# Input copied into one result array that both scatter rounds add to; one load per group in the last stage

**Profile.** How to read it: one execution, slowest core, us unless ns; L and a number is a source line. 1 busy time by engine, 2 the same in 40 slices (tenths; PEclk the granted TensorE clock), 3 DMA queues, 4 the chain that set the end, 5 groups by cost and what they waited for, 6 DMA issues and landing times. The chain is left out here.

```text
span 803.5 us, 16628 instructions
## 1 busy us (share of the span) xinstructions
PE 716.3 (89%) x5389; PEld 603.8 (75%) x5389; DVE 497.5 (62%) x1150; ACT 406.5 (51%) x912; POOL 480.4 (60%) x555
## 2 busy tenths in 40 slices
PE   6889879969999998999998886998998995999994
PEld 3666646659997998898886665998776775999894
DVE  5888857798649469866799402332997003665663
ACT  4777657657579539850254543320454553333331
POOL 3005777397788788101377775440477775687885
PEclk9999989989999999999699999998899998999998
DMA  9503653203222530000466665000266756799996
GB/s 289 199 27 94 179 184 131 86 16 107 93 86 82 164 108 2 2 2 14 118 189 185 199 201 151 1 0 1 80 180 180 213 166 223 236 305 314 308 312 211
DMA packets 90750, 113.24 MB, mean 141 GB/s; under 512 B 8908, under 2 KB 79160, under 8 KB 90424
## 3 DMA queue, kind: packets, MB, share of 16 engines
q1 hardware_dynamic: 76856, 74.43, 31.6%
q0 software_dynamic: 13824, 37.91, 13.1%
HBM read 59.71 MB, written 52.59 MB: 140 GB/s over the span
## 5 line engine op out<-in xcount | busy, mean ns | idle before, releaser
L868 POOL DMA_INDIRECT ys<-xs x144 | 149.6, 1039 | 77.7 <-ACT xs L980 43.6
L1801 PE MATMUL pYb<-we_sb,xsT 128*128 x576 | 148.8, 399 | 7.8 <-issue 5.6
L723 POOL DMA_INDIRECT rows<-ring,place x128 | 126.6, 989 | 43.7 <-issue 41.5
L1801 PEld LDWEIGHTS pYb<-we_sb,xsT 128*128 128x128 f32 x576 | 102.1, 194 | 37.1 <-issue 26.3
L980 ACT ACTIVATE xs<-pYb,xs 128x256 f32<-128x256 f32 x144 | 60.5, 472 | 91.2 <-PE pYb L1801 90.4
L1623 PE MATMUL qb<-wq,qx 128*128 128x392 f32 x256 | 92.6, 512 | 8.2 <-DVE qkv L1231 8.2
L1433 DVE SCALAR_TENSOR_TENSOR Vr<-bank,twoI 128x512 f16<-128x512 f32 x123 | 75.1, 680 | 12.8 <-PE bank L1755 11.6
L1623 PEld LDWEIGHTS qb<-wq,qx 128*128 128x128 f32 x256 | 48.5, 197 | 43.6 <-issue 13.6
L980 ACT ACTIVATE xsT<-pYb 128x512 f32<-128x512 f32 x72 | 43.0, 598 | 53.8 <-PE pYb L1789 53.7
L980 ACT ACTIVATE Xr<-bank 128x512 f16<-128x512 f32 x100 | 56.4, 604 | 15.9 <-PE bank L1734 13.9
L1721 PE MATMUL bank<-Xr,Sr 128*128 128x128 f16 x492 | 52.0, 229 | 5.5 <-ACT Xr L980 2.0
(11 more groups left out here) (246 smaller groups left out, 1645.0 us busy)
## 6 DMA issues: line engine op xcount, KB each, us to landing
xs<-rows SPq DMA_DIRECT2D x144, 129.0 KB, 2.7
yin<-ys SPq DMA_DIRECT2D x32, 512.0 KB, 5.7
ring<-in_x SPq DMA_DIRECT2D x16, 512.0 KB, 8.7
xin<-in_x SPq DMA_DIRECT2D x16, 512.0 KB, 6.5
out<-obuf SPq DMA_DIRECT2D x16, 512.0 KB, 3.4
v_dram<-qkv SPq DMA_DIRECT2D x16, 256.0 KB, 2.6
vin<-v_dram SPq DMA_DIRECT2D x16, 256.0 KB, 6.3
ys<-xs POOLq DMA_INDIRECT x144
```

The source lines that it names most:

```text
L723: gp.indirect_dma_start(rows[r], bass.IndirectOffsetOnAxis(ap=place[:, q, r, t:t + 1], axis=0), ring[q % 3][:, t, columns(r)], None).then_ ...
L868: gp.indirect_dma_start(ys[r], bass.IndirectOffsetOnAxis(ap=xs[slot][:, t, id_of(r)].bitcast(I32), axis=0), xs[slot][:, t, x_of(r)], None) ...
L1801: ins = mm(pYs[n % 2][:, t], xsT[n % 2][:, t, c], we_sb[:, c, bass.ds(at, D)], start=(c == 0), stop=(c == DC - 1))
```

**Starting point.**

| what | value |
|---|---|
| time, median of 3 (lowest, highest) | 803.7 us (798.46, 806.9) |
| profiled execution, its time and span | 805.21 us, 803.5 us |
| busy share of the span: PE, DVE, ACT, POOL | 89%, 62%, 51%, 60% |
| scatters of the first round (GpSimd) | 395.3 us to 492 us |
| scatters of the second round (GpSimd) | to 667 us |
| last stage: first load issued, last sum begun | 668.54 us, 798.83 us |
| one transfer of `yin` (512 KB), issue to landing | 5.7 us |
| one transfer of `out` (512 KB), issue to landing | 3.4 us |

**Reference program.**

```python
xn = layernorm(x)
# attention, H = 128, one step per token, state A (inverse) and M per batch
u = k / (norm(k) + 1e-6);  Au = A @ u
denom = 1 + u @ Au
A = A - outer(Au, Au) / denom
M = M + outer(v, (k @ q) * Au / denom)
attn = (M @ q) @ Wo.T + bo
# experts
gate = softmax(xn @ Wg + bg); keep the top 2 of 8, renormalised
ffn = sum over kept e of gate[e] * (xn @ We[e].T + be[e])
out = x + attn + ffn
```

**Modification.** One result array `ys` takes the place of two. SyncE copies the input into it, DRAM to DRAM, after its last store of V, in the time of the inverses. The scatters of both rounds carry an add, so each row lands as stored row plus new row; the first waits for the copy. In the last stage one array is loaded per group, GpSimd makes no sums, and VectorE adds the loaded tile itself to the projected attention.

```diff
-    ys = [nc.dram_tensor(f"ys{r}", [N + 2 * SPARE * P, D], F32, kind="Internal").ap() for r in range(RANKS)]
+    ys = nc.dram_tensor("ys", [N + 2 * SPARE * P, D], F32, kind="Internal").ap()
...
+            for b in range(B):
+                sp.dma_start(ys[b * T:(b + 1) * T, :].rearrange("(p n) d -> p (n d)", p=P),
+                             x[b].rearrange("(p n) d -> p (n d)", p=P)).then_inc(x_copied, 16)
             sp.wait_ge(spare_ready, 1)
...
             def load_in(k, par):
-                for r in range(RANKS):
-                    sp.dma_start(yin[r][par][:], ys_v[r][k]).then_inc(in_loaded[par], 16)
-                sp.dma_start(xin[par][:], x_v[k]).then_inc(in_loaded[par], 16)
+                sp.dma_start(yin[par][:], ys_v[k]).then_inc(in_loaded[par], 16)
...
                     gp.indirect_dma_start(
-                        ys[r], bass.IndirectOffsetOnAxis(ap=xs[slot][:, t, id_of(r)].bitcast(I32), axis=0),
-                        xs[slot][:, t, x_of(r)], None).then_inc(ys_sent[slot], 16)
+                        ys, bass.IndirectOffsetOnAxis(ap=xs[slot][:, t, id_of(r)].bitcast(I32), axis=0),
+                        xs[slot][:, t, x_of(r)], None, compute_op=ALU.add).then_inc(ys_sent[slot], 16)
...
+                if j == 0:
+                    pool.wait_ge(x_copied, 16 * B)
                 for n in range(j * PAIRS, (j + 1) * PAIRS):
                     send_back(n)
...
-            def add_in(k, par, i):
-                pool.wait_ge(in_loaded[par], i * 48 + 48)
-                st.done(gp.tensor_tensor(yin[0][par][:], yin[0][par][:], yin[1][par][:], ALU.add))
-                st.wait()
-                gp.tensor_tensor(xin[par][:], xin[par][:], yin[0][par][:], ALU.add).then_inc(in_summed, 1)
...
             def finish(k, par, i):
                 dve.wait_ge(out_full, k + 1)
-                dve.wait_ge(in_summed, k + 1)
+                dve.wait_ge(in_loaded[par], i * 16 + 16)
                 if not isinstance(i, int) or i:
                     dve.wait_ge(out_stored[par], i * 16)
-                v.tensor_tensor(obuf[par][:], pOut[:], xin[par][:], ALU.add).then_inc(out_ready, 1)
+                v.tensor_tensor(obuf[par][:], pOut[:], yin[par][:], ALU.add).then_inc(out_ready, 1)
```

More of the change, by code:

```diff
@@ L121, in build @@
     out_v = out.rearrange("b (k p) d -> k p b d", p=P)
-    ys = [nc.dram_tensor(f"ys{r}", [N + 2 * SPARE * P, D], F32, kind="Internal").ap() for r in range(RANKS)]
-    ys_v = [t[0:N, :].rearrange("(b k p) d -> k p b d", p=P, b=B) for t in ys]
+    ys = nc.dram_tensor("ys", [N + 2 * SPARE * P, D], F32, kind="Internal").ap()
+    ys_v = ys[0:N, :].rearrange("(b k p) d -> k p b d", p=P, b=B)
     rows = [nc.dram_tensor(f"rows{r}", [E * CAP + SPARE * P, ROW], F32, kind="Internal").ap() for r in range(RANKS)]
@@ L433, in build @@
             O_lo = sb("O_lo", [P, B, P], F32R)
-            xin = [sb(f"xin{i}", [P, B, D]) for i in range(2)]
-            yin = [[sb(f"yin{r}_{i}", [P, B, D]) for i in range(2)] for r in range(RANKS)]
+            yin = [sb(f"yin{i}", [P, B, D]) for i in range(2)]
             vin = [sb(f"vin{i}", [P, B, H]) for i in range(2)]
@@ L534, in build @@
         v_loaded = [sem(f"v_loaded{i}") for i in range(2)]
-        in_summed = sem("in_summed")
+        x_copied = sem("x_copied")
         out_ready = sem("out_ready")
@@ L968, in _ @@
                 stage_gates(k + 1)
-                add_in(k, par, k // 2)
                 pool.wait_ge(gates_staged, k + 2)
-                pool.wait_ge(in_summed, k + 1)
             stage_gates(K - 1)
-            for k in (K - 2, K - 1):
-                add_in(k, k % 2, K // 2 - 1)
         @block.scalar
```

**Outcome.** Change in run time: +9.4%.

The kernel after takes 878.81 us (877.12 to 879.7) against 802.98 us (798.46 to 806.9): a ratio of 1.0942 with a 95% interval of 1.0905 to 1.0978. The kernel is 9.4% slower, where a gain of about 1% was forecast. The profiled execution has a span of 875.4 us, against 803.5 us before.

What follows compares the result with a forecast made beforehand. The prediction took GpSimd's scatters to pace the expert rounds and TensorE's own work to bound the last stage after the change; 803.7 - 9.5 + 1 = 795.2 us, predicted as 795 us, range 785 to 834.

Steps and rivals of the forecast that it cites:

- The step that failed: Expert rounds: adding lifts the DMA share from 0.60 to about 0.9, fitting GpSimd's pace if issue stays at 1 us.
- case for the other side: Expert rounds: each adding scatter holds GpSimd or its queue 0.25 us longer, 36 us in all, giving 830 us.
- The pacing: Expert rounds: GpSimd sets the pace with 144 scatters at 1039 ns and some 0.3 us between them.
- The DMA load: Expert rounds: each scatter's 0.37 us of all 16 DMA engines doubles, because an add also reads the stored row.
- The last stage: Last stage: fewer loads, no GpSimd sums and shorter V scaling leave TensorE's own work, a gain of about 9.5 us.
- The copy of the input: Inverses: 8 MB read and written within over 150 us of half-idle DMA, given no cost.
- The later landing: End of both expert rounds: adding scatters land later, given 1 us in total.

**Why the prediction was wrong.**

The measured time, 878.81 us, comes mainly from one thing: a scatter that adds occupies GpSimd for 1.548 us, where one that stores takes 0.960 us, and GpSimd issues 144 of them back to back in two rounds that it paces. That adds 144 x 0.588 = 84.7 us. With the add taken out of the scatters and everything else of the change left in, the kernel took 791.41 us, 1.5% under the kernel before (ratio 0.985, interval 0.9822 to 0.9878).

- **The step that failed** is the one that priced the adding scatter by its load on the DMA engines, which "just fits GpSimd's pace if its issue stays at 1 us". The issue did not stay: the median went from 0.960 to 1.548 us. The forecast's case for the other side was this very mechanism, but sized at 0.25 us a scatter, 36 us in all; it measured 0.588 us, which put the time beyond the upper end of the range, 834 us. No row of the kernel before holds an adding scatter, so nothing there bounded that term; 0.25 us was a guess, and the range treated it as a bound.
- **The pacing was read rightly.** The forecast took GpSimd for the engine that sets the pace of the rounds, so that every tenth of a microsecond on a scatter counts 144 times. The rounds grew by 42.0 and 42.4 us, and 72 x 0.588 is 42.3. The whole of the added price lay on the path. It holds the other way too: with the store put back and half of the rows left out, each scatter is 0.053 us shorter than with all rows, and the rounds fell by 3.7 and 3.6 us, about 72 x 0.053.
- **The DMA load was undersized too, and it was not the cause.** The forecast doubled the 0.37 us that a scatter takes of the 16 DMA engines. Measured over the stretch from the first of them to the end, it is 0.35 us (12.4% of 408.2 us, over 144 scatters) when they store and 1.12 us (33.5% of 483.4 us) when they add: three times as much, with 144 packets per scatter in place of 48. An estimate from the rounds as they ran (0.85 of 138.87 us busy, 118 us) says that this load would not have fitted into the 97 us of a round either. The Trainium skill, "Collectives: The Full Stack", section "The bandwidth ceiling: the fold count and why AG ≠ RS ≠ AR", says of collectives that a reducing transfer issues two read descriptors per chunk where a copy issues one; the load measured here grew by more than that, and the profile's count of HBM reads, 51.32 MB with the add and without, does not show the second read. Yet the DMA engines did not set the time: with half the width, their share in the rounds fell from 0.85 and 0.81 to 0.64 and 0.59, and the kernel still took 878.04 us, with the scatter at 1.548 us.
- **The last stage was right in mechanism and a little undersized.** Forecast was 9.5 us from one load in place of three and no GpSimd sums; it gave 11.05 us in the profile (136.50 to 125.45), the later landing of the last scatter included, and 12.5 us where the scatters only store. TensorE, idle 10.9 of 113.4 us over the steps after the first, is idle 1.5 of 101.4 us and now sets an even step of 6.91 us up to the last two.
- **The copy of the input cost nothing that can be seen**, as forecast: it raised the DMA share between 156 and 200 us from 0.18 to 0.79, and the first scatter of the rounds began at 392.20 us against 395.32 us. Why it came earlier no run shows.
- **The later landing** was given 1 us for the ends of both rounds. A scatter lands 4.4 us after its issue in the median, 2.7 us where the scatters only store. Behind the second round GpSimd's wait for it grew from 1.97 to 2.78 us; behind the first its wait did not grow (2.79 us, for VectorE, in the kernel before, 2.67 us after).
- **TensorE's clock** had no term. The 1.65 us more between the rounds are nearly all due to one group of eight products that ran at a granted clock of 0.50 (1.2 GHz) instead of 1.00, in 3.33 us instead of 1.75, after TensorE had waited 15.09 us instead of 4.60 for the end of the first round.

Sum of the profile, stretch by stretch: 803.5 - 3.1 + 42.0 + 1.65 + 42.4 - 11.05 = 875.4 us.

A saving of 11 us in the last stage was thus bought with 84 us on the engine that paced the stages before it. What GpSimd does in the added time no trace here shows. The Trainium skill, "DMA: Bandwidth & Descriptors", section "SWDGE vs HWDGE vs iDMA", says that a GpSimd core computes the descriptors of its own transfers in software; the trace agrees in this much, that the added time sits inside GpSimd's instruction and does not change with the bytes. Why most of it stays when rows go is open. Spreading more rows over one adding instruction, or adding in only one of the rounds, was not tried.

**What to carry to other kernels.**

Before work is moved into a transfer, find who issues that transfer and whether that engine paces the stage: an add in the scatter took the sums off GpSimd in a stage where they cost 11 us, and put 84 us on the same engine where each 0.1 us counted 144 times. A term of which the profile holds no sample deserves one measured instruction, or a range as wide as that ignorance. Where an instruction's minimum and median agree to 6 ns, as here, its price may lie in the issuing engine: halve rows and bytes apart to see which of them it follows.

**What the runs showed of the hardware that was not expected.**

- GpSimd's time for an indirect scatter is mostly a price per instruction: storing 128 rows 0.960 us and 64 rows 0.907 us; adding 128 rows 1.548, 64 rows 1.413 and 32 rows 1.309 us. The width of the row (1 KB or 512 B, adding) made no difference, nor does the price follow the packets: 48 of them take 0.960 us when 128 rows are stored and 1.309 us when 32 are added.
- The first dozen or so adding scatters of a round take longer, up to 2.2 us, and fall step by step to the median; until then they take nearly the same with 128, 64 and 32 rows (the third of round 1: 2.17, 2.17 and 2.18 us). Why is open.
- A storing scatter of 128 rows leaves 48 packets, an adding one 144; with 64 and 32 adding rows the queue's counts give 80 and 48. That fits one packet per row and 16 more when adding, and four rows per packet and 16 more when storing (64 storing rows: 32).
- An estimate: had GpSimd's issue stayed at 0.96 us, the DMA engines would have been the next limit. In the rounds of the kernel after they were busy for 0.85 of 138.87 us and 0.81 of 138.42 us, 118 and 112 us, more than the 97 and 96 us that a round took before.
- With TensorE waiting more in the rounds, its granted clock there was 0.89 and 0.92 instead of 1.00, and the experts' matmuls took 430 ns in the mean instead of 399. TensorE did not set the pace there, so this cost nothing in the rounds themselves; what the wait cost behind the first round, 1.58 us, stands above.
